# Routed experts in blocks of 256 rows, with the up weights as the stationary operand

**Trace summary.** The page is one execution under the profiler, slowest core; times in us unless marked ns, Lnnn a source line. Parts: engine busy times, 40 slices in busy tenths (PEclk is TensorE's granted clock), DMA queues, the critical chain, the costliest instruction groups (busy, mean ns, idle before and its releaser), DMA issues. The chain is left out here.

```text
span 1072.7 us, 21189 instructions
## 1 busy us (share of the span) xinstructions
PE 955.9 (89%) x5920; PEld 843.0 (79%) x5921; DVE 612.2 (57%) x1539; ACT 448.8 (42%) x882; POOL 382.7 (36%) x425
## 2 busy tenths in 40 slices
PE   4787777886339999999999999999989999999997
PEld 3576666774329889999999999999978888888887
DVE  3787777777434344444444444444476767767676
ACT  3665655663124344444444444444453333333331
POOL 3257777777669400000000000000005645545452
PEclk9988878887559999999999999999999999999999
DMA  5356657544655422222222222222224645546433
GB/s 147 114 182 231 199 180 235 197 150 172 236 199 187 171 73 74 76 77 74 78 73 78 73 76 76 76 76 73 78 77 137 190 144 156 162 135 187 149 111 118
DMA packets 109795, 142.04 MB, mean 132 GB/s; under 512 B 19136, under 2 KB 96192, under 8 KB 108608
## 3 DMA queue, kind: packets, MB, share of 16 engines
q1 hardware_dynamic: 96464, 100.17, 29.7%
q0 software_dynamic: 13296, 41.44, 11.0%
HBM read 80.75 MB, written 60.82 MB: 132 GB/s over the span
## 5 line engine op out<-in xcount | busy, mean ns | idle before, releaser
L1120 POOL DMA_INDIRECT y_in<-expert_rows,rows_l x128 | 133.8, 1045 | 561.8 <-issue 476.5
L954 DVE TENSOR_TENSOR xT_lo<-ps_X,xT_hi 128x256 fp32r<-128x256 f32 x136 | 57.8, 425 | 268.9 <-ACT xT_hi L907 268.9
L903 ACT ACTIVATE hid<-ps_H 128x512 f32<-128x512 f32 x136 | 81.3, 598 | 271.2 <-PE ps_H L996 271.2
L1020 PE MATMUL ps_Y<-w_hi,hT_hi 128*128 x544 | 164.4, 302 | 0.2 <-DVE hT_lo L958 0.2
L345 POOL DMA_INDIRECT regions<-xn,scatter_row x128 | 135.7, 1060 | 49.1 <-issue 48.8
L1020 PE MATMUL ps_Y<-w_hi,hT_lo 128*128 x544 | 153.0, 281 | 0.0
L1020 PE MATMUL ps_Y<-w_lo,hT_hi 128*128 x544 | 153.0, 281 | 0.0
L996 PE MATMUL ps_H<-w_hi,xT_hi 128*128 x272 | 109.5, 403 | 5.0 <-DVE xT_lo L954 3.4
L996 PE MATMUL ps_H<-w_hi,xT_lo 128*128 x272 | 108.4, 398 | 0.0
L996 PE MATMUL ps_H<-w_lo,xT_hi 128*128 x272 | 107.3, 395 | 0.0
L1020 PEld LDWEIGHTS ps_Y<-w_hi,hT_lo 128*128 128x128 f32 x544 | 103.4, 190 | 0.0
(11 more groups left out here) (170 smaller groups left out, 2087.3 us busy)
## 6 DMA issues: line engine op xcount, KB each, us to landing
rows<-regions SPq DMA_DIRECT2D x136, 128.0 KB
expert_rows<-y_sb SPq DMA_DIRECT2D x136, 128.0 KB
x_sb<-in_x SPq DMA_DIRECT2D x16, 512.0 KB
x_again<-in_x SPq DMA_DIRECT2D x16, 512.0 KB
x_rows<-x SPq DMA_DIRECT2D x16, 512.0 KB
xn_cols<-xn2T SPq DMA_DIRECT2D x16, 512.0 KB
xT<-xn_cols SPq DMA_DIRECT2D x16, 512.0 KB
x_in<-x_rows SPq DMA_DIRECT2D x16, 512.0 KB
```

Source lines behind the costliest of these rows:

```text
L903: act.activation(hid[:, par], ps_H[:, par], ACT.Silu).then_inc(S["silu_ready"], 1)
L954: dve.tensor_tensor(xT_lo[:, 1 - par].rearrange("p k t -> p (k t)"), ps_X[:, 0:D], q.bitcast(F32), ALU.subtract).then_inc(S["xlo_ready"], 1)
L1020: last = pe.matmul(ps_Y[:, par, 0:D], lhs[:, par, k], rhs[:, bass.ds(base2 + (WC + k * D), D)], start=(n == 0), stop=(n == 3 * KH - 1))
L1120: pool.indirect_dma_start(out=y_in[:, par, s, t], out_offset=None, in_=y_dram, in_offset=bass.IndirectOffsetOnAxis(ap=rows_l[:, par, c:c + ...
```

**Timings so far.**

| | us |
|---|---|
| median of 3 runs | 1077.11 |
| lowest to highest | 1074.91 to 1077.15 |
| span of the profiled execution | 1072.7 |

**Task.**

```python
x = x + gnn(layernorm(x), adj, W, a)            # masked softmax over the 64 nodes of a graph
xf = layernorm(x).reshape(-1, 256)
logits = xf @ gate_w.T                          # 8 experts
topk_w, idx = top_k(logits, 2)
topk_w = softmax(topk_w)
comb = zeros((n, 8)).at[arange(n)[:, None], idx].add(topk_w)
h = silu(einsum('td,ehd->teh', xf, w1))         # 256 -> 512
eo = einsum('teh,edh->ted', h, w2)              # 512 -> 256
routed = einsum('te,ted->td', comb, eo)
shared = silu(xf @ sg_gate.T) * (xf @ sg_up.T) @ sg_down.T
x = x + routed + shared
```

**Change tried.** Stage B works on 71 blocks of 256 rows. The up product has 128x128 tiles of up weights as the stationary operand and the block's 256 transposed rows as the moving one, so the hidden values come out with hidden units on partitions, as the down product wants them, and the transposes of the hidden values and their PSUM tile are gone. The raw up weights of all experts are loaded at the start of stage B and stay on chip; ScalarE and VectorE split one expert's up weights anew for each block, two blocks ahead, into two buffers. The down weights are split once by GpSimd, all eight experts'. In one iteration TensorE does the up product of block j, the transposes of the rows of j+1 and the down product of j-1. The padding behind each expert's rows grows from 128 to 256 rows. Block bookkeeping (tables, offsets, counts) follows the new block size; those lines are left out of the diff.

```diff
@@ -76,14 +76,15 @@
     WC = KD * H
-    REG = T + P
-    NB = 2 * T // P + E
+    BT = 2 * P
+    REG = T + BT
+    NB = 2 * T // BT + E - 1
...
-    y_dram = nc.dram_tensor("expert_rows", [NB * P, D], F32, kind="Internal").ap()
+    y_dram = nc.dram_tensor("expert_rows", [NB * BT, D], F32, kind="Internal").ap()
...
-        w_raw = keep("w_raw", [P, 2, 2 * WC])
-        w_first = (sem("w_first_even"), sem("w_first_odd"))
+        w_raw = keep("w_raw", [P, 4, WC])
+        w2_loaded = [sem(f"w2_loaded_{n}") for n in range(4)]
...
-            for e in range(2):
-                sp.dma_start(w_raw[:, e], experts[:, e]).then_inc(w_first[e], 16)
+            for e in range(4):
+                sp.dma_start(w_raw[:, e], experts[:, e, WC:2 * WC]).then_inc(w2_loaded[e], 16)
             sp.wait_ge(S["pad_ready"], 1)
             for e in range(E):
-                first = sp.value_load(pad_row[0:1, e:e + 1], min_val=0, max_val=E * REG - P)
-                sp.dma_start(regions[bass.ds(first, P), :], zero_rows[:]).then_inc(S["padded"], 16)
+                first = sp.value_load(pad_row[0:1, e:e + 1], min_val=0, max_val=E * REG - BT)
+                sp.dma_start(regions[bass.ds(first, BT), :].rearrange("(t p) d -> p t d", p=P), zero_rows[:]).then_inc(S["padded"], 16)
...
@@ -795,36 +797,39 @@
-        w_hi = sb("w_hi", [P, E * 2 * WC], F32R)
-        w_lo = sb("w_lo", [P, E * 2 * WC], F32R)
-        rows = sb("rows", [P, 4, D])
-        xT_hi = sb("xT_hi", [P, 2, KD, P], F32R)
-        xT_lo = sb("xT_lo", [P, 2, KD, P], F32R)
-        hid = sb("hid", [P, 2, H])
-        hT_hi = sb("hT_hi", [P, 2, KH, P], F32R)
-        hT_lo = sb("hT_lo", [P, 2, KH, P], F32R)
-        y_sb = sb("y_sb", [P, 2, D])
+        w_hi = sb("w_hi", [P, E * WC], F32R)
+        w_lo = sb("w_lo", [P, E * WC], F32R)
+        up_raw = sb("up_raw", [P, E * WC])
+        up_hi = sb("up_hi", [P, 2, WC], F32R)
+        up_lo = sb("up_lo", [P, 2, WC], F32R)
+        rows = sb("rows", [P, 4, BP, D])
+        xT_hi = sb("xT_hi", [P, 2, KD, BT], F32R)
+        xT_lo = sb("xT_lo", [P, 2, KD, BT], F32R)
+        hid = sb("hid", [P, KH, BT])
+        hT_hi = sb("hT_hi", [P, 2, KH, BT], F32R)
+        hT_lo = sb("hT_lo", [P, 2, KH, BT], F32R)
+        y_sb = sb("y_sb", [P, 2, BP, D])
...
-        ps_X = psum("ps_X", [P, 512])
-        ps_H = psum("ps_H", [P, 2, H])
-        ps_HT = psum("ps_HT", [P, 2, KH, P])
-        ps_Y = psum("ps_Y", [P, 2, 512])
+        ps_X = psum("ps_X", [P, KD, BT])
+        ps_H = psum("ps_H", [P, KH, BT])
+        ps_Y = psum("ps_Y", [P, BP, 512])
...
-        EARLY = 6
+        EARLY = 2
+        LOOPS = (NB - 7) // 4
...
-            for j in range(NB - 4, NB + 2):
+            for j in range(4 + 4 * LOOPS, NB + 1):
                 body(j, j % 4)
...
-                r = sp.value_load(tile_row[0:1, bass.ds(j, 1)], min_val=0, max_val=E * REG - P)
-                sp.dma_start(rows[:, slot], regions[bass.ds(r, P), :]).then_inc(S["rows_loaded"][slot], 64)
+                r = sp.value_load(tile_row[0:1, bass.ds(j, 1)], min_val=0, max_val=E * REG - BT)
+                sp.dma_start(rows[:, slot], regions[bass.ds(r, BT), :].rearrange("(t p) d -> p t d", p=P)).then_inc(S["rows_loaded"][slot], 64)
...
-                if inside(j - 2, NB):
-                    sp.wait_ge(S["y_copied"], j - 1)
-                    row = (j - 2) * P
-                    dst = y_dram[row:row + P] if isinstance(j, int) else y_dram[bass.ds(row, P)]
-                    sp.dma_start(dst, y_sb[:, par]).then_inc(S["y_stored"][par], 32)
-            for j in range(3):
+                if inside(j - 1, NB):
+                    sp.wait_ge(S["y_copied"], j * BP)
+                    row = (j - 1) * BT
+                    dst = y_dram[row:row + BT] if isinstance(j, int) else y_dram[bass.ds(row, BT)]
+                    sp.dma_start(dst.rearrange("(t p) d -> p t d", p=P), y_sb[:, 1 - par]).then_inc(S["y_stored"][1 - par], 32)
+            load(0, 0)
+            for e in range(E):
+                sp.dma_start(up_raw[:, e * WC:(e + 1) * WC], experts[:, e, 0:WC]).then_inc(S["up_loaded"][e], 16)
+            for j in range(1, 3):
                 load(j, j)
...
-            pool.wait_ge(w_first[1], 16)
-            pool.wait_ge(S["w_first_split"], 2)
-            pool.dma_start(w_raw[:, 0], experts[:, 2]).then_inc(S["w_loaded"][0], 16)
-            pool.sem_inc(S["w_split"], 1)
-            for e in range(1, E):
-                c = slice(e * 2 * WC, (e + 1) * 2 * WC)
-                if e >= 2:
-                    pool.wait_ge(S["w_loaded"][e % 2], 16 * (e // 2))
-                pool.tensor_copy(w_hi[:, c], w_raw[:, e % 2]).then_inc(S["w_split_hi"], 1)
-                pool.wait_ge(S["w_split_hi"], e)
-                pool.tensor_tensor(w_lo[:, c], w_raw[:, e % 2], w_hi[:, c].bitcast(F32), ALU.subtract).then_inc(S["w_split"], 1)
-                if e + 2 < E:
+            for e in range(E):
+                c = slice(e * WC, (e + 1) * WC)
+                pool.wait_ge(w2_loaded[e] if e < 4 else S["w2_next"][e - 4], 16)
+                pool.tensor_copy(w_hi[:, c], w_raw[:, e % 4]).then_inc(S["w_split_hi"], 1)
+                pool.wait_ge(S["w_split_hi"], e + 1)
+                pool.wait_ge(S["up_loaded"][e], 16)
+                pool.tensor_tensor(w_lo[:, c], w_raw[:, e % 4], w_hi[:, c].bitcast(F32), ALU.subtract).then_inc(S["w_split"], 1)
+                if e + 4 < E:
                     pool.wait_ge(S["w_split"], e + 1)
-                    pool.dma_start(w_raw[:, e % 2], experts[:, e + 2]).then_inc(S["w_loaded"][e % 2], 16)
+                    pool.dma_start(w_raw[:, e % 4], experts[:, e + 4, WC:2 * WC]).then_inc(S["w2_next"][e], 16)
             pool.wait_ge(S["w_split"], E)
-            pool.dma_start(w_raw[:].rearrange("p e c -> p (e c)")[:, 0:3 * WC], shared).then_inc(s_loaded, 16)
+            pool.dma_start(w_raw[:, 0:3].rearrange("p e c -> p (e c)"), shared).then_inc(s_loaded, 16)
             pool.wait_ge(s_loaded, 16)
         @block.scalar
         def _(act):
-            def body(j, slot):
+            def split_up(j, par, waiting):
+                base = act.value_load(tile_exp[0:1, bass.ds(j, 1)], min_val=0, max_val=(E - 1) * WC)
+                if waiting:
+                    act.wait_ge(S["w_split"], act.value_load(tile_num[0:1, bass.ds(j, 1)], min_val=1, max_val=E))
+                    hold(act, S["held"])
+                wait_if(act, S["h_ready"], (j - 1) * 2)
+                act.copy(up_hi[:, par], up_raw[:, bass.ds(base, WC)]).then_inc(S["uphi_ready"], 1)
+            def silu(j, par, h):
+                ks = slice(2 * h, 2 * h + 2)
+                act.wait_ge(S["h_ready"], j * 2 + (h + 1))
+                wait_if(act, S["hlo_ready"], (j - 1) * 2 + (h + 1))
+                act.activation(hid[:, ks], ps_H[:, ks], ACT.Silu).then_inc(S["silu_ready"], 1)
+            def split_hidden(j, par, h):
+                ks = slice(2 * h, 2 * h + 2)
+                act.wait_ge(S["silu_ready"], j * 2 + (h + 1))
+                wait_if(act, S["y_ready"], (j - 1) * BP)
+                act.copy(hT_hi[:, par, ks], hid[:, ks]).then_inc(S["hhi_ready"], 1)
+            def body(j, slot, waiting=False):
                 par = slot % 2
                 if inside(j, NB):
-                    act.wait_ge(S["h_ready"], j + 1)
-                    act.activation(hid[:, par], ps_H[:, par], ACT.Silu).then_inc(S["silu_ready"], 1)
+                    silu(j, par, 0)
+                    split_hidden(j, par, 0)
+                if inside(j + 1, NB) and (isinstance(j, int) and j < 0):
+                    split_up(j + 1, 1 - par, waiting)
+                if inside(j, NB):
+                    silu(j, par, 1)
                 if inside(j + 1, NB):
                     act.wait_ge(S["xT_ready"], j + 2)
...
-                    act.copy(xT_hi[:, 1 - par].rearrange("p k t -> p (k t)"), ps_X[:, 0:D]).then_inc(S["xhi_ready"], 1)
-                if inside(j - 1, NB):
-                    act.wait_ge(S["hT_ready"], j)
-                    wait_if(act, S["y_ready"], j - 2)
-                    act.copy(hT_hi[:, 1 - par], ps_HT[:, 1 - par]).then_inc(S["hhi_ready"], 1)
-            act.wait_ge(w_first[0], 16)
-            for h in range(2):
-                c = slice(h * WC, (h + 1) * WC)
-                act.copy(w_hi[:, c], w_raw[:, 0, c]).then_inc(S["w_first_hi"], 1)
-            steps(act, body)
+                    wait_if(act, S["h_ready"], j * 2)
+                    act.copy(xT_hi[:, 1 - par], ps_X[:]).then_inc(S["xhi_ready"], 1)
+                if inside(j, NB):
+                    split_hidden(j, par, 1)
+                if inside(j + 2, NB):
+                    split_up(j + 2, par, waiting)
+            steps(act, body, True)
...
+            def split_hidden(j, par, h):
+                ks = slice(2 * h, 2 * h + 2)
+                dve.wait_ge(S["hhi_ready"], j * 2 + (h + 1))
```

(171 more changed lines are left out.)

1 line of the change is left out of this document (removed).

**Forecast.** TensorE's stream bounds the expert stage: 473 us for 136 blocks becomes 440 for 71, 33 less. Giving back 8 at the start and 2 in the tail nets 23 to 25, so 1077 becomes 1052 us, range 1038 to 1068.

**Outcome.** The edit saved 2.4% of the run time.

| | before | after |
|---|---|---|
| median, us | 1076.01 | 1049.59 |
| lowest to highest | 1071.89 to 1077.15 | 1044.81 to 1050.80 |
| span of the profiled execution | 1072.7 | 1049.0 |

The ratio is 0.9756, 95% interval 0.9727 to 0.9785: 26 us faster. First the page of the changed kernel: busy time of the engines, the two rows of digits for TensorE, and the groups that answer to those shown before.

What follows compares the result with a forecast made beforehand.

Steps and rivals of the forecast that it cites:

- The cost of a block: Stage B on TensorE: a 256-row block takes about 6.2 us, from up products, four transposes and down products.
- The step that carried the sum: Up product in stage B: 256-column products cost about 0.12 us each, as the twelve down products of that shape do.
- The steady saving: Stage B loop: 136 old blocks at 473 us become 71 blocks at 440 us, 33 us less.
- Splits on ScalarE and VectorE: Up-weight splits, once per block: VectorE needs 4.2 of 6.2 us, ScalarE about the same, so they fit.
- The strongest way to a slower end: Stage B: transposes-to-splits chain doesn't fit behind the down product; blocks 7 us or more, about 1110 us; slower overall 0.07.
- The term that was off: Start and end of stage B: 8 us net given back at the start, 2 more in the tail.
- The cause named for the start: Start of stage B: 4 MB of up weights queued before block 1's rows, 18 us at 231 GB/s.
- a net of 23 to 25 forecast: Whole kernel: gain of 23 to 25 us after start and tail losses, 1077 becoming 1052 us.

**Why the prediction was nearly right, and which term was off.**

The main cause of the 26 us: the transposes of the hidden values are gone from a stage in which TensorE never waits. With the old operand order put back, blocks of 256 rows kept, eight transposes per block came back at 0.79 us, a block took 6.925 us instead of 6.193, and the kernel 1103.4 us, 31 us more than the kernel before on the same chip. Neither half of the change pays alone: the new order with blocks of 128 rows took 1241.6 us, because a product of 128 columns cost 0.11 us, nearly what one of 256 does.

The account per 256 rows, from the traces (mean blocks between about 400 and 710 us):

| | old order | new order |
|---|---|---|
| blocks of 128 rows | 2 x 3.473 = 6.95 us, 136 blocks: 472 us | 2 x 4.630 = 9.26 us, 136 blocks: 630 us |
| blocks of 256 rows | 6.925 us, 71 blocks: 492 us | 6.193 us, 71 blocks: 440 us |

- **The cost of a block.** The forecast was 6.2 us from the old timeline: up product 2.8 to 3.0, four transposes of rows 0.38, down product 3.0. The trace has 2.88, 0.35 and 2.96. The step that carried the sum, that a product of 256 columns costs about 0.12 us whichever operand is stationary, was read off the down product, which already had that shape.
- **The steady saving.** Forecast 33 us, measured 472.4 less 439.7, or 32.7. The three more blocks' worth of rows (18,176 against 17,408) are in it at 3 x 6.19 = 18.6 us.
- **Splits on ScalarE and VectorE.** Forecast: 4.2 of 6.2 us for VectorE, the same for ScalarE, off the path. Measured 62.3 and 60.4 us of 100, 3.9 and 3.7 us per block. With the splits cut to 8 columns the block stayed at 6.193 us.
- **The strongest way to a slower end**, a chain of splits that doesn't fit behind the down product and blocks of 7 us or more, did not come about: in the steady stage the first up product of a block finds its operands ready, and TensorE is busy 100.00 of 100.00 us.
- **The term that was off: what the start and the tail give back.** The forecast took 8 us for the start, from 18 us of queue between the rows of blocks 0 and 1, and 2 us for the tail. The measured start is the time from TensorE's first transposes to those of the 513th row, less what 512 rows cost at the steady pace. It is 8.1 us in the kernel after, 7.1 in a second run of it, and 3.1 before: 4 to 5 us more, not 8. The rest of the stage, tail included, exceeds the steady pace by 0.5 to 1 us less than before, not by 2 more. Together 3.5 to 4 us were given back, not 10.
- **The cause named for the start was wrong too.** The queue was there, but shorter than 18 us: the second transposes came 13 to 14 us after the first, since the DMA engines moved 365 to 428 GB/s at that point and not the 231 of the earlier stretch that the forecast used. TensorE stood idle for it only 0.24 to 0.98 us, since the first up product was itself late (7.9 and 8.2 us behind the first transposes, 1.8 before), behind the landing and the splits of the first weights. With the rows put ahead of the queue the kernel took 1049.3 us against 1048.4 of the unaltered one beside it. So a loss was forecast for a cause that costs 1 us at most, and put too high.
- **The clock is not the reason.** The forecast had no term for it. The first up products ran in part at a granted clock of 0.50, which cost about 3.4 us after, against the pace at 1.00; the kernel before lost about 3 us in the same way, its first transposes of hidden values included. So little of the difference is its work. It does move the start from run to run: the second up product, 2.88 us in the steady stage, took 4.26 and 4.47 us in two traces of the changed kernel, and 2.97 to 2.99 us in three of variants altered only at the start or in the splits. Why the clock fell back in some and not in others stays open.
- **Why the total is still so close.** Stage B gained 29 us in two traces (483.5 to 454.7 and 454.3), against a net of 23 to 25 forecast (33 less 10 is 23; the 1052 took the 25). Of that, 2.5 to 5 us are missing from the spans (which shrank by 26.7 and 23.7), in stages A and C and the handoff, which differ by as much between runs of one kernel. The forecast 1052 lies so near the measured 1049.6 because the start and tail, put about 6 us too high, were partly offset by such differences; that part of the agreement is luck.

**What to carry to other kernels.**

When TensorE never waits, count its instructions by shape and ask which of them only repair a layout; choosing the stationary operand so that the product comes out in the layout of the next step removes them. Check that the moving operand stays wide: with a new stationary tile for each product, 128 columns cost 0.11 us and 256 cost 0.12, so halving the width saves next to nothing, and here the blocks had to grow with the new order. Price a queue or a late load by what the waiting engine could have done otherwise at that moment, not by the length of the queue.

**What the hardware showed that I had not expected.**

**VectorE slowed by GpSimd, through the place its operands lie.** In the new layout VectorE subtracts two operands in SBUF (hidden value and its high part); before, one of the two was in PSUM. The groups of VectorE, each line with its mean ns behind the busy time. Before, while GpSimd splits weights (318 to 361 us):

```profile
L958 DVE TENSOR_TENSOR hT_lo<-ps_HT,hT_hi 128x512 fp32r<-128x512 f32 x12 | 8.3, 692 | 0.8
```

After, while GpSimd splits weights (318 to 352 us):

```profile
L981 DVE TENSOR_TENSOR up_lo<-up_raw,up_hi 128x1024 fp32r<-128x1024 f32 x6 | 14.0, 2330 | 18.9 <-ACT up_hi L907 18.9
L975 DVE TENSOR_TENSOR hT_lo<-hid,hT_hi 128x512 fp32r<-128x512 f32 x8 | 12.3, 1535 | 2.0 <-ACT hT_hi L921 2.0
L992 DVE TENSOR_TENSOR xT_lo<-ps_X,xT_hi 128x512 fp32r<-128x512 f32 x5 | 3.4, 683 | 1.0 <-ACT xT_hi L936 1.0
```

After, with GpSimd idle (400 to 700 us):

```profile
L975 DVE TENSOR_TENSOR hT_lo<-hid,hT_hi 128x512 fp32r<-128x512 f32 x96 | 65.9, 687 | 70.3 <-ACT hT_hi L921 70.3
L981 DVE TENSOR_TENSOR up_lo<-up_raw,up_hi 128x1024 fp32r<-128x1024 f32 x49 | 60.0, 1225 | 14.1 <-ACT up_hi L907 14.1
```

The same subtraction of 512 elements takes 687 ns with GpSimd idle and 1535 ns beside it, while the one that reads PSUM stays at 683 ns. DMA traffic is not the reason: from 335 to 340 us the DMA engines were busy 5% of the time and GpSimd 4.92 of 5.00 us, and the subtractions were slow all the same.

```profile
335.00:340.00 5.00, 5.00 (x45) 5.00 (x44) 5.00 (x6) 2.67 (x5) 4.92 (x3) 1.00 0.05 16
...
335.16 1.95 DVE L975 TENSOR_TENSOR hT_lo<-hid,hT_hi 128x512 fp32r<-128x512 f32 x1
337.04 2.05 DVE L981 TENSOR_TENSOR up_lo<-up_raw,up_hi 128x1024 fp32r<-128x1024 f32 x1
```

A little later a split of 3.43 us held up VectorE's copy out of PSUM, and TensorE waited for that copy:

```profile
343.28 3.43 DVE L981 TENSOR_TENSOR up_lo<-up_raw,up_hi 128x1024 fp32r<-128x1024 f32 x1
346.63 0.74 DVE L1003 COPY y_sb<-ps_Y 128x256 f32<-128x256 f32 x2
...
347.29 0.38 PE L1056 MATMUL ps_Y<-w_hi,hT_hi 128*128 x1 [1.05 <-DVE y_sb L1003]
```

With the splits cut to 8 columns that stall is absent. With the rows ahead of the queue the first two blocks were 1.8 us sooner than in the second run of the changed kernel (1.5 us of it by the granted clock), and the rest of the stage took 1.5 us longer, with two such stalls, of 1.13 and 1.14 us, where the other has one of 1.14.

The Trainium skill, page "SBUF — State Buffer", section "SBUF: two separate sides", says that VectorE with two SBUF inputs and a GpSimd operation that reads SBUF exclude each other for a whole instruction. The trace agrees: in the run in which ScalarE's first split no longer waited for GpSimd's, VectorE took 3.31 us for a split that takes 1.23 alone, begun 0.12 us behind a GpSimd subtraction of 2.34.

**Full clock does not give twice the speed of half.** At a granted clock of 0.5, at the start of the stage, products of 256 columns follow each other every 0.213 us; at 1.0 every 0.120, where half would be 0.107. Products of 512 columns go from 0.427 to about 0.23. No run here tells whether the weight loads, which take up 100% of the loop after, are the reason.
